# Routing of the experts brought forward, three quanta of expert weights placed among the first maxima, and the order of the row maxima changed, in an attention and mixture-of-experts kernel

## The chip, the cores and the metric

The kernel runs on the 8 cores of one Trainium2 chip. Two cores share one sequence of the batch of four: each takes the queries of its own 512 rows (64 of every 128), and both need all 1024 keys. The metric is the device time of the slowest core in microseconds (us); lower is better.

## The reference, cut to what matters

```
x: (4, 1024, 256), 16 heads of 64, 32 experts, 8 tokens for each expert
xn = layernorm(x)
q, k, v = xn @ Wq, xn @ Wk, xn @ Wv;  q, k = rope(q), rope(k)
attn = softmax(causal(q k^T / 8));  a = (attn v) @ Wo + bo
probs = softmax(xn @ gate_w.T + gate_b, over the tokens)      # a column for each expert
vals, idx = top_k(probs, 8 tokens of each expert)
merged[e] = sum_k vals[e,k] * xn[idx[e,k]]                    # one row for each expert
h[e] = gelu([merged[e], 1] @ w1[e]);  o[e] = [h[e], 1] @ w2[e]
f[token] += vals[e,k] * o[e]                                  # back to the 8 tokens
out = x + a + f
```

All of it is computed in 32 bits. Each core does all 32 experts for its sequence, so it reads all of w1 and w2, 64 pieces of 1 MB.

## The kernel before, in words

**Start.** x is normalised, turned and split into a high and a low part (`xT`), and the first fills (projections) run: `("k", 0, 0)`, `("q", 0, 0)`, `("k", 0, 1)` for pair 0, four of values, and `("k", 1, 0)`. A fill of k or q is followed by its rope: on DVE a shuffle and a product with `cos` (L753, L754), on POOL a product with `sin` and a sum (L441, L444), on ACT `high` and `again` (L569, L576), and on DVE `low` (L350), two products of 64x512 that read two SBUF operands.

**Routing.** `logits` (L1155) makes the gate's logits with tokens along the row. ACT's `scaled_logits` and DVE's `natural_logits` bring them from the core's own order of tokens (own rows first) to the natural order, which `largest` and `choose` need to find the top eight (`L`, `Lr`, `Ls` and `W` are views of the tile `OT`, so the profile calls them OT). ACT takes the exponential, POOL multiplies it with the mask of the chosen (L494), ACT multiplies with each half's gate scale (L652, L653), and POOL adds the halves back in the core's order (L502). PE then turns the gates with an identity (L1216), `merged` is made (L1223, L1236), and DVE's `experts_operand` (L809) spreads it into `mq`, the left operand of two experts. The maxima's first ten (`FIRST_SHARED`) are on PE and DVE ahead of the turn.

**Steps.** 8 pairs of heads (P) by 5 sets of key tiles (g) make 40 steps. In a step PE does: `scores` (L1056), the step's fill, one quantum of the experts, `values` (L1144) of the same step; ACT takes the exponential of the scores (L559, named acc for g = 0 and PT else), and POOL sums it into `acc`. At g = 0 PE also makes the sums of the pair before (L1094) into the bank `pM`, from which ACT's `copy_sums` (L600) takes them at the end of its own list of the step.

**Row maxima.** The softmax of pair P + 1 is shifted by a bound for each row, found in pair P: ten products `max` (m = 0 to 4, two heads, L1082) into the single bank `pM`, each read by DVE (L773 masked, L776 unmasked) before the next may overwrite it. The results of m = 0 and 1 go to `nm` directly, those of m = 2 to 4 to `parts`. After the last, (4, 1), DVE takes two minima of `parts` (L782, L784), PE turns `nm` (`shift`, L1087) and DVE writes it into `Q2` (L792), which the next pair's scores wait for. `NEXT_MAX` says at which g each maximum stands, and `places_of` where in a step: places 0, 1, 2 and 3 are before the scores, after them, after the fill, and after the quantum.

**Experts.** A quantum (layer, G, i) is two experts of one layer, 32 matmuls in 16 + 16 (L1129), each 16 on one 1 MB slot of a ring of four. SP issues the load of a slot when the quantum before on that slot is done (L429). A group G has two quanta of layer 1 and two of layer 2; `experts_hidden` (L818) adds the bias after the first two, ACT's Gelu follows (L666, with a table load ahead and one behind, for Exp), `turn` on PE (L1102) and on DVE (`hm`, L800, 128x1024) makes the operand of layer 2. The 32 quanta stand in steps 0 to 31, one in each:

```
QUANTUM = {q: n for n, q in enumerate(QUANTA)}
STEP_OF = QUANTUM
    _s = STEP_OF[2, _G, 0] - 1
    _early = STEPS[_s][1] == SETS - 1 and (_G == 0 or STEP_OF[2, _G - 1, 1] < _s)
    TURN_AT[STEPS[_s - _early]] = _G
GELU_AT = {STEPS[STEP_OF[1, G, 1] + 1]: G for G in range(GROUPS)}
```

So a Gelu follows one step after the second quantum of layer 1, and the turn one step before the first of layer 2. DVE's part of a quantum or a turn (L809, L818, L800) stands in its list of the step after.

## Time and profile before

| | before |
|---|---|
| median of 3 runs (lowest to highest) | 343.76 us (343.66 to 344.78) |
| the profiled execution: its own time, its span | 343.06 us, 341.2 us (slowest of 8 cores, 337.0 to 341.2) |
| PE, DVE busy, share of the span | 84%, 74% |
| ACT, POOL busy, share of the span | 49%, 50% |
| DMA read from HBM | 74.58 MB, 220 GB/s over the span |

The profiled execution's time is 1.86 us more than its span, and 0.7 us less than the median of the runs shown. PE is a pipelined engine, so its busy share says that it was seldom without work, not that it ran at its peak. Steps are best told apart by the exponentials of ACT, one in each: the start of exp(P, g) is where the scores of that step were ready.

### The profile page before, as it was taken

To read this page: it belongs to the slowest core of one execution; us is meant where nothing else is said; L and a number is where in the kernel's file an instruction comes from. 1 tells how busy PE (TensorE), PEld (TensorE's weight loads), DVE (VectorE), ACT (ScalarE), POOL (GpSimd) and SP (SyncE) were. 2 spreads that over 40 slices of the span, in tenths; PEclk is the share of its full clock that TensorE was granted. 3 is DMA by queue.
4 is the path that set the end of the run, shared out by engine and by line. 5 is a ranking of instruction groups with operands and counts; after the bars stand their busy time and mean duration, and the time that the engine had idled before them with its cause. 6 is when DMAs were issued, how large, how long until landed. Compare 5 with 4: busy or idle time off the path is not lost.

```text
span 341.2 us, 6333 instructions; the slowest of 8 cores (337.0 to 341.2 us)
## 1 busy us (share of the span) xinstructions
PE 287.2 (84%) x2332; PEld 191.9 (56%) x2332; DVE 252.8 (74%) x464; ACT 166.4 (49%) x232; POOL 169.4 (50%) x136
## 2 busy tenths in 40 slices
PE   8498189769799979979878988998999889849995
PEld 8487145347456645646446644674466446625883
...
GB/s 160 209 111 284 193 0 63 184 282 278 269 277 256 294 292 261 305 337 323 341 334 240 328 328 291 307 294 333 291 302 305 301 307 61 45 1 2 0 2 61
DMA packets 13422, 75.52 MB, mean 221 GB/s; under 512 B 1744, under 2 KB 2896, under 8 KB 5072
## 3 DMA queue, kind: packets, MB, share of 16 engines
...
q14 instruction: 10, 0.08, 0.1%
HBM read 74.58 MB, written 0.52 MB: 220 GB/s over the span
## 4 chain that ended last, share of the span: by engine, by line
PE 47%; DVE 29%; DMA 11%; issue 6%; ACT 5%; POOL 1%; ACTq 0%; DVEq 0%
PE pX L1129 10%; DMA ring<-in_w 9%; PE pO L1144 6%; PE pM L1082 6%; PE pB L1056 5%; PE pF L1031 5%; DVE K L350 4%; DVE pM L773 4%; PE pF L1019 4%; PE pA L1056 3%; DVE rcp L850 2%; DMA xn<-in_xp 2%; DVE hm L800 2%; PE pF L1182 2%; DVE Q L350 2%
## 5 line engine op out<-in xcount | busy, mean ns | idle before, releaser
L463 POOL TENSOR_TENSOR acc<-acc,PT 128x896 f32<-128x896 f32 (+6 forms) x56 | 77.2, 1378 | 101.6 <-ACT PT L559 99.4
L773 DVE CUSTOM_DVE_ANT_0 pM<-pM,mask 128x256 f32<-128x256 f32 (+1 forms) x58 | 32.4, 559 | 28.8 <-PE pM L1082 28.7
L441 POOL TENSOR_TENSOR swap<-swap,sin 128x512 f32<-128x512 f32 x23 | 29.5, 1281 | 46.2 <-DVE swap L753 46.2
L1082 PE MATMUL pM<-K,Q 128*128 128x256 f32 (+1 forms) x101 | 35.6, 400 | 19.3 <-issue 5.9
L559 ACT ACTIVATE PT<-pA 128x1024 f32<-128x1024 f32 (+1 forms) x16 | 14.7, 917 | 56.5 <-PE pA L1061 51.6
L1031 PE MATMUL pF<-xT,wqk 128*128 128x512 f32 x132 | 37.0, 417 | 4.0 <-DVE hm L800 4.0
L1082 PEld LDWEIGHTS pM<-K,Q 128*128 128x128 f32 x101 | 17.9, 202 | 30.2 <-issue 14.7
L559 ACT ACTIVATE PT<-pB 128x1024 f32<-128x1024 f32 (+1 forms) x16 | 14.7, 919 | 40.3 <-PE pB L1061 40.3
L1129 PE MATMUL pX<-ring,hm 128*32 128x256 f32 x512 | 31.2, 382 | 3.2 <-DVE gh L818 1.7
L444 POOL TENSOR_TENSOR rot<-rot,swap 128x512 f32<-128x512 f32 x23 | 32.8, 1426 | 1.8
L1129 PE MATMUL pX<-ring,mq 128*32 128x256 f32 x512 | 32.3, 393 | 1.5 <-DMA ring<-in_w 1.5
L1144 PE MATMUL pO<-PT,V 128*64 128x448 f32 (+6 forms) x224 | 31.8, 399 | 0.9 <-ACT PT L559 0.9
L350 DVE TENSOR_TENSOR K<-rot,K 64x512 fp32r<-64x512 f32 x30 | 29.4, 979 | 1.3 <-ACT K L569 0.7
L1031 PEld LDWEIGHTS pF<-xT,wqk 128*128 128x128 f32 x132 | 24.6, 198 | 9.9 <-DVE hm L800 5.5
L1056 PE MATMUL pB<-Q,K 128*128 128x448 f32 (+7 forms) x128 | 25.1, 336 | 2.7 <-DVE Q L792 2.7
L776 DVE TENSOR_REDUCE parts<-pM 128x1 f32<-128x256 f32 (+1 forms) x43 | 21.8, 507 | 6.9 <-PE pM L1082 6.9
L850 DVE RECIPROCAL rcp<-rcp 128x128 f32<-128x128 f32 x28 | 25.5, 933 | 0.2
L1056 PEld LDWEIGHTS pB<-Q,K 128*128 128x128 f32 x128 | 21.0, 202 | 7.2 <-issue 6.3
L1144 PEld LDWEIGHTS pO<-PT,V 128*64 128x64 f32 x224 | 13.3, 136 | 20.6 <-issue 16.5
L1129 PEld LDWEIGHTS pX<-ring,hm 128*32 128x32 f32 x512 | 15.0, 109 | 16.5 <-issue 4.7
L1056 PE MATMUL pA<-Q,K 128*128 128x512 f32 (+7 forms) x128 | 23.9, 325 | 0.1
L1129 PEld LDWEIGHTS pX<-ring,mq 128*32 128x32 f32 x512 | 15.4, 113 | 15.1 <-issue 7.1
...
## 6 DMA issues: line engine op xcount, KB each, us to landing
...
```

The lines of the kernel that those rows point to most:

```text
L350: return dve.tensor_tensor(rest[(head(to),) + at], rot_of(ROPE[f])[head(h), :], first[(head(h),) + at].bitcast(F32), ALU.subtract)
L441: pool.tensor_tensor(turned, turned, table(sin, f), ALU.mult).then_inc(sin_done, 1)
L444: pool.tensor_tensor(rot_of(r), rot_of(r), swap_of(r), ALU.add).then_inc(rot_done, 1)
L463: pool.tensor_tensor(a, a, exps_of(P, g)[:, :, at:at + tile_width(j)], ALU.add).then_inc(acc_done, 1)
L559: act.activation(exps_of(P, g)[:, :, 0:w], bank_of(n)[:, :, 0:w], ACT.Exp, scale=SCALE).then_inc(exp_done, 1)
L773: op = dve.tensor_tensor_reduce(scores, scores, mask[:, BANK - w:BANK], -1.0, -USED, ALU.add, ALU.min, dst)
L850: dve.reciprocal(rcp[:, q], rcp[:, q]).then_inc(rcp_done, 1)
L1031: mm = pe.matmul(shaped(bank, f), wqk[:, hw, k, z * P128:(z + 1) * P128], src, start=(a == 0), stop=(a == 3 * KT - 1))
L1056: pe.matmul(bank[:, h, at:at + w], keys[:, P % 2, h, k], queries[:, P % 2, h, OWN * j:], start=(a == 0 and at == 0), stop=False)
L1082: mm = pe.matmul(bank[:, at:at + w], Q1[:, pair % 2, h, i * P128:(i + 1) * P128], K1[:, pair % 2, h, k0:k0 + w], start=True, stop=True)
L1129: mm = pe.matmul(bank[32 * j:32 * j + E, :], left, right, start=(n == 0 and u == 0 and c == 0), stop=(u == 1 and c == 1), skip_group_check ...
L1144: mm = pe.matmul(pO[h * DH:(h + 1) * DH, OWN * j:], V[:, P // 2 % 2, j, col], exps_of(P, g)[:, h, at:at + tile_width(j)], start=(g == 0), ...
```

## The change

1. The gates stay unscaled and unordered until PE turns them. ACT's Exp writes to a new view `Lx`, DVE multiplies by the mask (`gates`, instead of POOL), and makes `scaled_ident`, two 32x32 identities scaled by the gates' halves; PE turns with three small matmuls for each of 8 tiles in place of one. ACT's two scalings are halved in size and moved behind the first ropes, POOL's two sums become one that makes `own_gates`.
2. The routing comes first in every engine's list: the turn of the gates, `merged` and the first operands stand ahead of the first maxima.
3. Quanta 0, 1 and 2 stand among the ten first maxima; the other 29 in `LATER_STEPS`, which are steps 0 to 34 without 5, 10, 15, 20, 25 and 30, the g = 0 steps of pairs 1 to 6. `GELU_AT` and `TURN_AT` follow from that.
4. The maxima of the next pair come in the order m = 0, 2, 3, 4, 1; the last two results go to `nm` directly, `parts` is a table of 2 x 2 x 3 padded with -3e38, and one TENSOR_REDUCE takes the minima ahead of the last maximum. The last maximum, (1, 1), stands ahead of the scores of g = 4 (place 0), the shift stays at place 2. For pair 7 the maxima use `pM` alone, where before some used `pX`.
5. 40 warming matmuls instead of 28.

```diff
-STEP_OF = QUANTUM
+FIRST_QUANTA = QUANTA[:3]
+LATER_STEPS = [s for s in range(len(STEPS) - SETS) if s % SETS or not s]
+STEP_OF = dict(zip(QUANTA[len(FIRST_QUANTA):], LATER_STEPS))
...
-NEXT_MAX = {0: [], 1: [(0, 0), (0, 1), (1, 0)], 2: [(1, 1), (2, 0), (2, 1)], 3: [(3, 0), (3, 1), (4, 0)], 4: [(4, 1)]}
+NEXT_MAX = {0: [], 1: [(0, 0), (0, 1), (2, 0)], 2: [(2, 1), (3, 0), (3, 1)], 3: [(4, 0), (4, 1), (1, 0)], 4: [(1, 1)]}
...
     elif g == SETS - 1:
-        items = [None] + items
+        items = items[:1] + [None] + items[1:]
...
-            return pX if x[:2] == ("max", PAIRS - 1) and x[2] >= 2 and x[3] else pM
+            return pM
...
-            pool.wait_ge(ex_done, 1)
-            pool.tensor_tensor(L, L, Ls, ALU.mult).then_inc(masked, 1)
...
-                    if (m, h) == (4, 1):
+                    if (m, h) == ((1, 0) if pair else (4, 1)):
 
                         dve.wait_ge(shared_read, SHARED[x] + 1)
-                        dve.tensor_tensor(parts[:, :, 3:4], parts[:, :, 3:4], parts[:, :, 6:7], ALU.min).then_inc(part_min, 1)
-                        dve.wait_ge(part_min, pair + 1)
-                        dve.tensor_tensor(nm[:, :].rearrange("p (h r) -> p h r", h=2)[:, :, 2:4], parts[:, :, 2:4],
-                                          parts[:, :, 4:6], ALU.min).then_inc(nm_done, 1)
+                        dve.tensor_reduce(nm[:, :].rearrange("p (h r) -> p h r", h=2)[:, :, 2:4], parts[:, :, :, :], AX_X,
+                                          ALU.min).then_inc(nm_done, 1)
...
+                dve.wait_ge(route, 6)
+                dve.tensor_tensor(scaled_ident[:, :, :], ident[:, 0:E].unsqueeze(1).to_broadcast([P128, 2, E]),
+                                  half_gate[:, :].unsqueeze(2).to_broadcast([P128, 2, E]), ALU.mult).then_inc(route, 1)
+
+            def gates():
+
+                dve.tensor_tensor(W, Lx, Ls, ALU.mult).then_inc(w_ready, 1)
...
+            for x in FIRST_SHARED[:2]:
+                shared(x)
+            quantum(FIRST_QUANTA[0], 0)
+            quantum(FIRST_QUANTA[0], 1)
+            for x in FIRST_SHARED[2:4]:
+                shared(x)
+            quantum(FIRST_QUANTA[1], 0)
+            quantum(FIRST_QUANTA[1], 1)
+            for x in FIRST_SHARED[4:10]:
+                shared(x)
+            quantum(FIRST_QUANTA[2], 0)
+            quantum(FIRST_QUANTA[2], 1)
+            shared(("shift", 0))
```

How this moves instructions is seen at three places. The first is PE at the end of the start, from the maxima to the first scores (L1056): before.

```order
L1082 MATMUL pM<-K,Q 128x512
L1082 MATMUL pO<-K,Q 128x512
L1216 MATMUL pX<-ident,OT 128x32 x8
L1087 MATMUL pM<-ident,nm 128x128
L1223 MATMUL pX<-xn,hm 32x256 x8
L1056 MATMUL pA<-Q,K 128x512 x4
```

The same place in the change, from the matmuls of merged (L1242) on.

```order
L1242 MATMUL pM<-quarters,hm 128x32 x2
L1093 MATMUL pM<-K,Q 128x256 x2
L1093 MATMUL pO<-K,Q 128x256 x2
L1141 MATMUL pX<-ring,mq 32x256 x16
L1093 MATMUL pM<-K,Q 128x512
L1093 MATMUL pO<-K,Q 128x512
L1141 MATMUL pX<-ring,mq 32x256 x16
...
L1093 MATMUL pM<-K,Q 128x512
L1093 MATMUL pO<-K,Q 128x512
L1141 MATMUL pX<-ring,mq 32x256 x16
L1099 MATMUL pM<-ident,nm 128x128
L1068 MATMUL pA<-Q,K 128x512 x4
```

Three quanta (L1141) now stand between the maxima (L1093), the third directly ahead of the shift (L1099), which the first scores wait for.

The second is ACT at the g = 0 step of pair 5, from the exponential of g = 0 (acc) to that of g = 1 (PT): before.

```order
L559 ACTIVATE acc<-pB 128x1024
L569 ACTIVATE Q<-rot 64x512 x2
L576 ACTIVATE Q<-rot 64x512 x2
L532 ACTIVATE wqk<-qk_raw 128x512
L600 ACTIVATE rcp<-pM 128x512
L559 ACTIVATE PT<-pA 128x1024
```

And in the change.

```order
L556 ACTIVATE acc<-pB 128x1024
L566 ACTIVATE Q<-rot 64x512 x2
L573 ACTIVATE Q<-rot 64x512 x2
L664 ACT_TABLE_LOAD
L664 ACTIVATE gh<-gh 128x256
L529 ACTIVATE wqk<-qk_raw 128x512
L597 ACTIVATE rcp<-pM 128x512
L556 ACT_TABLE_LOAD
L556 ACTIVATE PT<-pA 128x1024
```

The Gelu and its two table loads now stand in this step, ahead of the copy of the sums (L600 before, L597 now); the same holds for pairs 1 to 6.

The third is DVE at g = 4 of pair 4, from the last reciprocal of g = 3 to `low`: before.

```order
L850 RECIPROCAL rcp<-rcp 128x128
L800 TENSOR_TENSOR hm<-pF,own_expert 128x1024
L773 ISA pM,parts<-pM,mask 128x512
L773 ISA parts 128x1
L782 TENSOR_TENSOR parts<-parts 128x2
L784 TENSOR_TENSOR nm<-parts 128x2x2
L809 TENSOR_TENSOR mq<-mT,own_expert 128x128
L753 STREAM_SHUFFLE swap<-pF 128x512
L754 TENSOR_TENSOR rot<-pF,cos 128x512
L792 TENSOR_TENSOR Q<-pM,sel 64x512 x2
L350 TENSOR_TENSOR K<-rot,K 64x512 x2
```

And in the change, from the minimum of `parts` (L784), which stands at the end of g = 3.

```order
L784 TENSOR_REDUCE nm<-parts 128x2x2
L850 RECIPROCAL rcp<-rcp 128x128
L775 ISA pM,nm<-pM,mask 128x512
L775 ISA nm 128x1
L809 TENSOR_TENSOR mq<-mT,own_expert 128x128
L751 STREAM_SHUFFLE swap<-pF 128x512
L752 TENSOR_TENSOR rot<-pF,cos 128x512
L792 TENSOR_TENSOR Q<-pM,sel 64x512 x2
L352 TENSOR_TENSOR K<-rot,K 64x512 x2
```

Between the last maximum (L773 before, L775 now) and the shift's product (L792) the two minima are gone, and so is the turn's product (L800), which now stands at g = 1 of the pair.

## Rows read from the trace of the kernel before

**Rows 1.** Windows: us, busy PE, PEld, DVE, ACT, POOL, PEclk, DMA share, GB/s.
```profile
36.00:51.80 15.80, 9.16 (x37) 4.49 (x36) 14.39 (x32) 4.04 (x6) 7.23 (x5) 0.51 0.16 66
95.40:276.70 181.30, 162.01 (x1489) 103.60 (x1488) 142.73 (x254) 93.73 (x130) 91.71 (x70) 0.99 0.95 301
```
**Rows 2.** Timeline of ACT: exponentials that open pairs 0, 1, 4, 5, 6, 7.
```profile
53.84 1.03 ACT L559 ACTIVATE acc<-pA 128x1024 f32<-128x1024 f32 x1 [12.96 <-PE pA L1061]
...
95.35 1.03 ACT L559 ACTIVATE acc<-pB 128x1024 f32<-128x1024 f32 x1 [1.46 <-PE pB L1061]
...
205.94 1.03 ACT L559 ACTIVATE acc<-pA 128x1024 f32<-128x1024 f32 x1 [0.74 <-PE pA L1061]
...
242.07 1.02 ACT L559 ACTIVATE acc<-pB 128x1024 f32<-128x1024 f32 x1
...
276.73 1.02 ACT L559 ACTIVATE acc<-pA 128x1024 f32<-128x1024 f32 x1 [0.83 <-PE pA L1061]
...
309.75 1.02 ACT L559 ACTIVATE acc<-pB 128x1024 f32<-128x1024 f32 x1 [2.24 <-PE pB L1061]
```
**Rows 3.** Timeline of ACT: exponentials of pair 4 at g = 1, 3 and 4.
```profile
214.24 1.03 ACT L559 ACTIVATE PT<-pB 128x1024 f32<-128x1024 f32 x1 [0.65 <-PE pB L1061]
...
228.02 1.02 ACT L559 ACTIVATE PT<-pB 128x1024 f32<-128x1024 f32 x1 [3.43 <-PE pB L1061]
233.79 0.60 ACT L559 ACTIVATE PT<-pA 128x512 f32<-128x512 f32 x1 [4.75 <-PE pA L1061]
```
**Rows 4.** Timeline, pair 4 at g = 0: ACT's Gelu and sums, PE's next maximum.
```profile
209.58 1.28 ACT L666 ACT_TABLE_LOAD   x1
210.87 0.42 ACT L666 ACTIVATE gh<-gh 128x256 f32<-128x256 f32 x1
...
211.71 0.58 ACT L600 ACTIVATE rcp<-pM 128x512 f32<-128x512 f32 x1
...
212.34 0.51 PE L1082 MATMUL pM<-K,Q 128*128 128x256 f32 x2 [1.23 <-ACT rcp L600]
```
**Rows 5.** Waits: us in total, times, longest us.
```profile
PE pM L1087 <- DVE nm L784: 11.2, 7, 3.8
```
**Rows 6.** Timeline, pair 1 at g = 4: minima, POOL, fill, shift, quantum.
```profile
124.97 1.53 PE L1031 MATMUL pF<-xT,wqk 128*128 128x512 f32 x6
...
126.77 1.26 POOL L449 TENSOR_TENSOR OT<-OC,rcp 128x512 f32<-128x512 f32 x1
126.87 1.19 DVE L784 TENSOR_TENSOR nm<-parts 128x4 f32<-128x4 f32 x1
...
128.20 0.30 PE L1087 MATMUL pM<-ident,nm 128*128 128x128 f32 x1 [1.70 <-DVE nm L784]
128.43 1.93 PE L1129 MATMUL pX<-ring,hm 128*32 128x256 f32 x32
129.30 1.39 DVE L792 TENSOR_TENSOR Q<-pM,sel 64x512 fp32r<-64x512 f32 x2
```
**Rows 7.** Timeline of PE, pair 3 at g = 1: a fill behind a turn.
```profile
178.40 1.69 PE L1019 MATMUL pF<-wv,xT 128*128 128x256 f32 x12 [0.39 <-DVE hm L800]
```
**Rows 8.** Timeline of DVE, pair 0 at g = 2.
```profile
73.16 2.40 DVE L350 TENSOR_TENSOR K<-rot,K 64x512 fp32r<-64x512 f32 x2 [0.68 <-ACT K L569]
```
**Rows 9.** Timeline of DVE in the start, and the first scores on PE.
```profile
29.34 1.22 DVE L844 TENSOR_TENSOR OT<-OT 128x1024 f32<-128x1024 f32 x1
...
35.44 2.00 DVE L857 TENSOR_TENSOR half_gate<-half,rtotal 128x2 f32<-128x2 f32 x1
37.47 3.40 DVE L350 TENSOR_TENSOR K<-PT,K 64x512 fp32r<-64x512 f32 x2
40.91 0.43 DVE L773 CUSTOM_DVE_ANT_0 pM<-pM,mask 128x256 f32<-128x256 f32 x1
...
51.74 1.99 PE L1056 MATMUL pA<-Q,K 128*128 128x512 f32 x4
```
**Rows 10.** The ring's loads (L429): time from issue to landing.
```profile
DMA to landing us min/median/max: 5.9/9.3/16.8
```

151 lines of the change are left out of this document (80 added, 71 removed).

## The prediction

> **What bounds the kernel now.** I read four views, in this order. First the windows by stage: over pairs 1 to 5, 181.3 us of the 341.2 us span, PE is busy for 162.0 us, DVE for 142.7, and the DMA engines for 0.95 of the time at 301 GB/s [rows 1]. So PE leads there, the stream of expert weights is close behind, and neither says alone what a removed piece is worth. At the end of the start, 36.0 to 51.8 us, it is otherwise: DVE is busy for 14.4 of 15.8 us, PE for 9.2 at a granted clock of 0.51, the lower of its two levels (1.2 GHz), and the DMA share is 0.16. DVE sets the pace, and the ring, full with four slots, stands still.
>
> Second, the exponentials in ACT's timeline. Pair 0 takes 95.35 - 53.84 = 41.51 us, pairs 1 to 5 take 276.73 - 95.35 = 181.38 us, pair 6 takes 33.02 us, and from its end to the span's end are 31.45 us [rows 2]. I take pair 4 as the pattern: 36.13 us, of which g = 0 takes 8.30, g = 1 and 2 together 13.78, g = 3 5.77 and g = 4 8.28 us [rows 2, 3].
>
> Third, which wait ends last in the two steps that the change touches most. At g = 0 of pair 4 PE's next maximum starts at 212.34, 1.23 us after PE was ready, right behind ACT's copy of the sums, which ends at 212.29. ACT did not wait for the sums: its list held the exponential, `high` and `again`, a table load, the Gelu and a weight cast without a gap to speak of, 6.4 us from the exponential at 205.94 [rows 2, 4]. At g = 4 of pair 1 the fill ends at 126.50, but the shift starts at 128.20: PE waits 1.70 us for the second minimum. That one takes 1.19 us for four elements, and ends at 128.06, as POOL's product does at 128.03 [rows 6]. Seven such waits take 11.2 us of PE, the longest 3.8 us [rows 5].
>
> Fourth, the ring's loads take 5.9 to 16.8 us from issue to landing, 9.3 us in the median [rows 10].
>
> **The change, part by part.**
>
> *Start.* The first maximum is read at 40.91, right behind the `low` of ("k", 0, 1), which took 3.40 us beside POOL's products [rows 9]. That `low` now comes after the fourth maximum, and the scale of the gates no longer stands behind POOL's mask product (2.00 us for two elements, of which I take off 1.8) [rows 9]. Ahead of the first read now come the mask product (1.22 us, as the 128x1024 product of [rows 9]), two 256-wide copies of 0.4, one of 64 of 0.2, two operands of 0.3 and the small scaled identity of 0.2; these are estimates by width from the same row. Together 40.9 - 3.4 - 1.8 + 3.1 = 38.8 us. From that read to the first scores are 10.83 us before [rows 9]; in it now come the `low` (1.4 us, undisturbed as POOL's work is over), two operands and a bias (1.0 us): scores at 52.0. PE's part is less certain. Quantum 0 follows the first two maxima, 39.2 to 41.1; each quantum takes 1.93 us at the full clock [rows 6]. Its two slots are then loaded again and land at 41.1 + 9.3 = 50.4, so quantum 2 ends at 51.4, and since it stands ahead of the shift, the shift (0.3), its product on DVE (1.39) [rows 6] and so the scores come at 53.1 and not at 52.0. The scores took 1.99 us at the lower clock [rows 1, 9]. PE now works through the start, so I give them 1.3 us, and the exponential starts at 54.4: **+0.6 us**. The bounds: -1.5 (loads in 5.9 us, 52.0 holds) to +7.5 (loads in 16.8 us). The three quanta themselves, 5.8 us of PE, are covered by DVE's maxima. The gates' 24 small matmuls in place of 8, and 12 more warming matmuls, lie in time in which PE waits for DVE or for x.
>
> *Pair 0.* It keeps five quanta. At g = 2 the maxima (3, 0) and (3, 1) stand where (2, 0) and (2, 1) stood, and need `low` of ("k", 1, 1), which ends at 75.56 [rows 8]. PE used to do a quantum meanwhile, now it waits: +1.6 us. At g = 4 the turn's product, as wide as the 1.22 us one of [rows 9], and the bias and operand (0.7 us) leave DVE's list, and the wait for the minima goes: -2.2 us. **-0.6 us**, with bounds of -2 and +2.
>
> *Pairs 1 to 5, g = 0.* Each loses a quantum, 1.93 us of PE. I take nothing for it. The Gelu now stands in this step of pairs 1 to 6, and ACT's list from the exponential to the copy of the sums is the one of pair 4, 6.4 us, whatever PE does [rows 4]. PE waits 1.2 + 1.9 us for it instead of 1.2. The step stays at 8.3 us. In pairs without a Gelu there (1, 2, 3 and 5), its table load and itself, 1.7 us [rows 4], even take time that was not taken. What the quantum gives is eaten by the Gelu's place.
>
> *g = 1 and 2.* The turn's product on DVE now stands behind the first maximum of g = 1, as in pair 3, where the fill began 0.65 us after the exponential and so 0.39 us late [rows 7]; with a maximum behind it later too I take +0.55 us. Pair 4 had neither there.
>
> *g = 3 and 4.* The last maximum stands before the scores, so its time moves from g = 4 to g = 3 and costs nothing. The minimum is taken ahead of it, off the path. What is late next is the rope and the shift's product: after the fill DVE needs the rope, about as long as the product behind it, and that product, 1.39 us [rows 6]: 2.8 us in all, after which the next scores may start. In pair 1 the product ended 130.69 - 126.50 = 4.2 us after the fill [rows 6]: -1.4. The turn leaves this step (0.45 us of wait, as the 0.39 of [rows 7]), and so does the Gelu's table load ahead of the next exponential, worth between 0 and its 1.28 us [rows 4], of which I take 0.55: -2.4 us together. Against it stands the operand (L809) in DVE's list of g = 4, which reads two SBUF operands. If it meets a POOL product, it waits as the minimum did, up to 1.3 us [rows 6]; I take 0.45, a third of it.
>
> The pattern pair becomes 36.13 + 0.55 - 2.4 + 0.45 = 34.7 us; five make 173.5 instead of 181.4: **-7.9 us**. In this are the few waits for the ring that pairs 2 and 3 had, since now four quanta, 8.4 MB, are needed in a pair instead of ten and a half: 242 GB/s, well under the 301 shown [rows 1].
>
> *Pair 6* gets two more quanta (3.9 us), at g = 2 to 4, where the longest wait for the minima stood (3.8 us) [rows 5]; DVE's list, now with one more turn, ends about as it did. **0 us**, from -1.5 to +3. *Pair 7*: its first scores followed that wait at the lower clock; now a quantum stands there: **-0.5 us**.
>
> Sum: 0.6 - 0.6 - 7.9 + 0 - 0.5 = -8.4 us. The profiled execution took 343.06 us; 334.7 by it. Its time lies 0.7 us under the median of the runs shown, so I forecast **335.4 us** against 343.76. Adding the bounds of the parts, its own range is 331 to 340.
>
> The minimum in its new form reads one SBUF operand, where the old ones read two and ended with POOL's product [rows 6]. By the Trainium skill (SBUF — State Buffer, Who interferes with whom) a tensor_reduce never contends with GpSimd on this chip, while a tensor_tensor with both inputs in SBUF does; by that rule the new minimum takes 0.2 us, by the row of the old one up to 1.2, and the trace agrees with the second half of the rule. The sum is the same by both, since the last maximum hides it.
>
> The table load is followed by the Gelu 0.01 us after its end [rows 4]. The Trainium skill (ScalarE: Activation LUTs, What ACT_TABLE_LOAD costs) gives a switch a drain of 1.38 us on top; by it each g = 0 step would be 1.4 us longer and the sum 6 x 1.4 = 8 us worse, a change that brings nothing. The trace does not agree here, and I stay with the row.
>
> **The rivals.**
>
> *PE is what binds g = 0 (chance 0.08).* Then the five quanta taken out count in full, 5 x 1.93 = 9.7 us more: 325.7 us. For it speaks PE's busy share, 162 of 181 us [rows 1]; against it that PE already waited for ACT in the one pair whose g = 0 has the new list [rows 4].
>
> *DVE's small products meet POOL (0.17).* The operand at g = 4 waits its full 1.3 us in six pairs: 7.8 us, less the 2.2 taken already: +5.6, 341.0 us. For it: four elements took 1.19 us [rows 6]. Against: the operand comes 1 us earlier than the old minimum, and DVE has that much slack before the fill ends.
>
> *The ring comes too late for the start (0.08), which makes it slower.* Quantum 2 stands ahead of the shift in PE's queue, so a late load holds the first scores, and with them all engines. It starts to cost at a landing 8 us after issue. At 16.8 us [rows 10] it costs 7.5 us there, and as four loads are then queued at once, the quanta of pair 0 wait some 2 us more: 335.4 + 9.5 = 344.9 us. The point from which this is slower than before is a landing of about 17 us. For it: with all cores loading, such times are seen. Against: the engines stand still until then, and four slots need 14 us at 301 GB/s [rows 1], the second of them only 7.
>
> That the change does not do what it says is no case: the lists of instructions show the order.
>
> **How the numbers follow.** The forecast has 0.67. A measurement of this kernel can tell a change of about 0.3%, 1.0 us, from none. Faster by more: the forecast, the first rival, and the second but for its tail, 0.88. Within: 0.05, from the tails of the last two. Slower: 0.07, the third. The range, 330.5 to 341.5 us, holds the forecast and most of the second rival and leaves out the first, the third and some tail, 0.2 in all.
>
> **What would show it.** The first scores near 53 us, with quanta between the maxima at full clock, and quantum 2 waiting at most 2 us for its slots. Every g = 0 step of pairs 1 to 5 near 8.3 us with PE idle 3 us behind ACT's copy of the sums. No wait of the shift for the minimum. The g = 4 steps near 6 us, and DMA share near 0.8 in pairs 1 to 5. The forecast is wrong if g = 0 is under 7 us, if g = 4 stays above 7, or if the first exponential starts after 57 us.

## The result, and the profile after

The changed kernel takes 346.84 us, the kernel before beside it 342.29 us: a ratio of 1.0124, with a 95% interval of 1.0092 to 1.0156. It is slower by 1.2%, where 335.4 us was forecast. Some executions have cores at a lower granted clock (near 0.88 or below) and take longer; in the group of the first four experiments below that holds for all those of the kernel before (346.8 us in place of 342.3), so the ratios of that group are about 1.3% too low to be set beside 1.0124, and e4 has none. The profiled execution took 346.84 us, its span 344.9 us, on core 0. The spans of the cores, with their granted clocks (fastest and slowest core shown):

```profile
core 0: 344.9 us, clock 0.920
...
core 4: 336.6 us, clock 0.948
```

The exponentials that open pairs 0, 1, 2, 5, 6 and 7 in ACT's timeline of core 0 (line 559 of before is 556 now):

```profile
64.16 1.03 ACT L556 ACTIVATE acc<-pA 128x1024 f32<-128x1024 f32 x1 [10.07 <-PE pA L1073]
...
107.72 1.03 ACT L556 ACTIVATE acc<-pB 128x1024 f32<-128x1024 f32 x1 [2.92 <-PE pB L1073]
...
142.21 1.03 ACT L556 ACTIVATE acc<-pA 128x1024 f32<-128x1024 f32 x1 [1.02 <-PE pA L1073]
...
245.66 1.03 ACT L556 ACTIVATE acc<-pB 128x1024 f32<-128x1024 f32 x1 [1.00 <-PE pB L1073]
...
280.41 1.03 ACT L556 ACTIVATE acc<-pA 128x1024 f32<-128x1024 f32 x1 [1.01 <-PE pA L1073]
...
314.81 1.02 ACT L556 ACTIVATE acc<-pB 128x1024 f32<-128x1024 f32 x1 [0.46 <-PE pB L1073]
```

Set beside [rows 2], slowest core against slowest core, the difference of 3.7 us in span is made up like this: start 64.16 - 53.84 = +10.3, pair 0 43.56 - 41.51 = +2.1, pairs 1 to 5 172.69 - 181.38 = -8.7, pair 6 34.40 - 33.02 = +1.4, and from there to the end 30.09 - 31.45 = -1.4. So the middle became as short as was forecast, and its gain was spent before it began. On core 6 of before the middle is longer than on the others; by medians of the eight cores it goes from 179.2 to 173.5 us, the first exponential from 53.4 to 62.5, pair 0 from 41.6 to 42.4.

This is PE's timeline in the start, on core 0:

```profile
30.12 2.85 PE L1031 MATMUL pA<-wv,xT 128*128 128x256 f32 x12 [2.52 <-ACT V L581]
32.89 0.63 PE L1226 MATMUL pM<-scaled_ident,OT 32*128 32x32 f32 x2
33.46 0.37 PE L1228 MATMUL pM<-scaled_ident,OT 32*64 32x32 f32 x4
33.76 0.40 PE L1226 MATMUL pM<-scaled_ident,OT 32*128 32x32 f32 x2
...
37.76 0.42 PE L1228 MATMUL pM<-scaled_ident,OT 32*64 32x32 f32 x4
38.11 2.93 PE L1031 MATMUL pB<-wv,xT 128*128 128x256 f32 x12
40.97 1.94 PE L1236 MATMUL pM<-xn,hm 128*32 128x256 f32 x16
42.83 2.14 PE L1043 MATMUL pF<-xT,wqk 128*128 128x512 f32 x6
44.81 0.53 PE L1242 MATMUL pM<-quarters,hm 128*128 128x32 f32 x4
45.80 0.47 PE L1093 MATMUL pM<-K,Q 128*128 128x256 f32 x2 [0.47 <-issue]
```

From the turn to the first maximum PE has no gap but one of 0.47 us: up to there it is the bound. Behind it PE waits again, 1.77 us ahead of the fourth pair of maxima (53.34) and 1.65 us for the shift's product (61.94). The small matmuls of the turn (three for a tile; the program's 24 are 48 records, two for each) fill 32.89 to 38.18, 5.3 us; behind them come the fill of v04, the merge of the tokens, the fill of k10 and the quarters, and only then the first maximum. The profile's windows of core 0 show what clock PE had, and that the DMA engines moved next to nothing from 38 to 44 us:

```profile
33.00:38.00 5.00, 5.00 (x48) 4.32 (x48) 0.00 (x0) 3.11 (x5) 4.26 (x5) 0.84 0.63 257
38.00:44.00 6.00, 6.00 (x35) 4.25 (x34) 2.22 (x4) 2.85 (x5) 0.74 (x1) 0.51 0.00 1
...
56.00:64.00 8.00, 6.35 (x41) 2.79 (x40) 4.80 (x11) 0.00 (x0) 1.40 (x2) 0.50 0.95 294
108.00:281.00 173.00, 156.99 (x1328) 105.87 (x1328) 129.76 (x244) 91.14 (x128) 93.03 (x70) 0.95 0.75 253
```

DVE, which set the pace before [rows 1], did nothing from 33 to 38 us. The last row covers the middle: DMA share 0.75, as forecast.

The middle's two places. At g = 0 of pair 4, where [rows 4] showed a wait of 1.23 us:

```profile
214.74 1.28 ACT L664 ACT_TABLE_LOAD   x1
216.03 0.42 ACT L664 ACTIVATE gh<-gh 128x256 f32<-128x256 f32 x1
...
216.88 0.58 ACT L597 ACTIVATE rcp<-pM 128x512 f32<-128x512 f32 x1
...
217.51 0.50 PE L1093 MATMUL pM<-K,Q 128*128 128x256 f32 x2 [2.68 <-ACT rcp L597]
217.85 2.38 PE L1068 MATMUL pB<-Q,K 128*128 128x448 f32 x8
```

PE waits 2.68 us, close to the 3.1 foreseen (1.2 + 1.9), and then computes the scores in 2.38 us, at half clock. The minimum, a tile's row with the smallest, median and longest time in ns, answers to [rows 6]:

```profile
L784 DVE TENSOR_REDUCE nm<-parts x8: 165/166/167, 57.1 to 307.4; 128x4 f32<-128x12 f32 x8
```

### The profile page after: what moved, and what is told of

It is laid out like the page before. It is cut to its first block, busy times and chain, and to the rows that moved or that the text cites. A ratio compares the mean times of both kernels' runs of the same rounds, so it can differ in the third digit from the quotient of the medians.

```text
span 344.9 us, 6462 instructions; the slowest of 8 cores (336.6 to 344.9 us)
## 1 busy us (share of the span) xinstructions
PE 301.0 (87%) x2396; PEld 207.5 (60%) x2396; DVE 236.9 (69%) x458; ACT 165.5 (48%) x232; POOL 163.9 (48%) x134
## 4 chain that ended last, share of the span: by engine, by line
PE 59%; DVE 15%; ACT 10%; issue 10%; POOL 2%; DMA 2%; ACTq 0%; DVEq 0%; POOLq 0%
PE pX L1141 11%; PE pM L1093 8%; PE pO L1156 6%; PE pF L1031 6%; PE pA L1068 6%; PE pF L1043 6%; PE pB L1068 5%; DVE K L352 3%; DVE Q L792 3%; ACT L664 2%; DMA xn<-in_xp 2%; PE pF L1194 2%; ACT Q L566 2%; DVE rcp L850 2%; POOL acc L465 1%
## 5 line engine op out<-in xcount | busy, mean ns | idle before, releaser
L465 POOL TENSOR_TENSOR acc<-acc,PT 128x896 f32<-128x896 f32 (+6 forms) x56 | 75.9, 1355 | 108.0 <-ACT PT L556 105.5
L1093 PE MATMUL pM<-K,Q 128*128 128x256 f32 (+1 forms) x105 | 38.6, 418 | 26.6 <-ACT rcp L597 15.6
L775 DVE CUSTOM_DVE_ANT_0 pM<-pM,mask 128x256 f32<-128x256 f32 (+1 forms) x60 | 33.9, 565 | 39.2 <-PE pM L1093 39.0
L1093 PEld LDWEIGHTS pM<-K,Q 128*128 128x128 f32 x105 | 20.0, 217 | 36.6 <-ACT rcp L597 16.7
L446 POOL TENSOR_TENSOR rot<-rot,swap 128x512 f32<-128x512 f32 x23 | 33.3, 1449 | 1.8
L1141 PE MATMUL pX<-ring,mq 128*32 128x256 f32 x512 | 33.1, 402 | 0.0
L1141 PE MATMUL pX<-ring,hm 128*32 128x256 f32 x512 | 32.7, 398 | 0.0
L778 DVE TENSOR_REDUCE parts<-pM 128x1 f32<-128x256 f32 (+1 forms) x45 | 22.6, 502 | 9.9 <-PE pM L1093 9.9
L1068 PE MATMUL pA<-Q,K 128*128 128x512 f32 (+7 forms) x128 | 25.4, 340 | 2.8 <-DVE Q L792 2.8
L1068 PEld LDWEIGHTS pA<-Q,K 128*128 128x128 f32 x128 | 22.3, 208 | 6.6 <-issue 5.3
L1068 PEld LDWEIGHTS pB<-Q,K 128*128 128x128 f32 x128 | 22.3, 208 | 6.3 <-issue 5.0
L1141 PEld LDWEIGHTS pX<-ring,mq 128*32 128x32 f32 x512 | 15.4, 114 | 15.1 <-issue 7.3
```

Of the source, the lines that this page charges most:

```text
L446: pool.tensor_tensor(rot_of(r), rot_of(r), swap_of(r), ALU.add).then_inc(rot_done, 1)
L465: pool.tensor_tensor(a, a, exps_of(P, g)[:, :, at:at + tile_width(j)], ALU.add).then_inc(acc_done, 1)
L775: op = dve.tensor_tensor_reduce(scores, scores, mask[:, BANK - w:BANK], -1.0, -USED, ALU.add, ALU.min, dst)
L1068: pe.matmul(bank[:, h, at:at + w], keys[:, P % 2, h, k], queries[:, P % 2, h, OWN * j:], start=(a == 0 and at == 0), stop=False)
L1093: mm = pe.matmul(bank[:, at:at + w], Q1[:, pair % 2, h, i * P128:(i + 1) * P128], K1[:, pair % 2, h, k0:k0 + w], start=True, stop=True)
L1141: mm = pe.matmul(bank[32 * j:32 * j + E, :], left, right, start=(n == 0 and u == 0 and c == 0), stop=(u == 1 and c == 1), skip_group_check ...
```

## The experiments

Each was run beside the kernel before on the same chip. That kernel's median was 346.8 us in the first group (the first four below) and 342.6 to 345.8 in the later ones, so ratios are compared within a group, and stages across them, by the length of each stage: the time of the first exponential, and the lengths of pair 0, of pairs 1 to 5 and of pair 6, each the median of the eight cores in the profiled execution.

| kernel | first exp | pair 0 | pairs 1-5 | pair 6 | median us | ratio to before (95%) |
|---|---|---|---|---|---|---|
| before | 53.4 | 41.6 | 179.2 | 33.2 | 342.3 | 1 |
| the change | 62.5 | 42.4 | 173.5 | 33.3 | 346.8 | 1.0124 (1.0092-1.0156) |
| e1 shift first | 60.9 | 42.6 | 173.1 | 33.3 | 345.6 | 0.9962 (0.9941-0.9984) |
| e2 fills first | 60.7 | 43.0 | 172.5 | 33.7 | 344.8 | 0.9966 (0.9941-0.9991) |
| e3 no swap | 56.8 | 42.7 | 173.5 | 33.3 | 342.6 | 0.9878 (0.9835-0.9921) |
| e4 maxima alone | 52.9 | 44.4 | 173.8 | 34.7 | 345.7 | none |
| e0 change again | 63.4 | 42.6 | 173.5 | 33.3 | 348.4 | 1.0153 (1.0106-1.0200) |
| e5 maxima back | 63.0 | 38.0 | 176.7 | 34.2 | 348.7 | 1.0176 (1.0137-1.0215) |
| e6 gelu later | 62.8 | 42.6 | 171.0 | 33.3 | 346.3 | 1.0111 (1.0057-1.0165) |
| e9 start alone | 59.7 | 41.6 | 174.2 | 35.5 | 345.8 | 1.0114 (1.0059-1.0169) |
| e12 reduce alone | 53.4 | 40.8 | 173.9 | 33.9 | 338.2 | 0.9841 (0.9716-0.9966) |
| e13 stacked | 60.4 | 43.5 | 173.2 | 33.3 | 345.0 | 1.0057 (1.0013-1.0100) |
| e11 gelu at 3 | 63.2 | 43.5 | 169.2 | 34.3 | 344.5 | 1.0056 (1.0020-1.0092) |
| e8 maxima mended | 53.0 | 41.1 | 176.2 | 30.7 | 336.9 | 0.9823 (0.9712-0.9934) |
| e14 mended change | 60.8 | 38.5 | 170.4 | 33.8 | 339.3 | 0.9905 (0.9873-0.9937) |
| e15 reduce, turn first | 53.3 | 41.2 | 174.4 | 30.1 | 334.7 | 0.9761 (0.9681-0.9841) |
| e16 pair 0 old order | 62.2 | 39.6 | 173.4 | 33.3 | 344.0 | 1.0027 (0.9992-1.0062) |
| e17 no swap, no quanta | 55.7 | 41.8 | 173.3 | 35.4 | 342.3 | 0.9945 (0.9903-0.9987) |
| e18 filler | 65.5 | 42.6 | 173.3 | 34.0 | 351.8 | 1.0230 (1.0139-1.0321) |

### The start

**e0, the change once more**, as it is.

> The change itself once more, as the measure for the other kernels of this group. Theory (the start lost 5 to 10 us, pairs 1 to 5 won 8): 1.00 to 1.015 of the kernel before, with the first exponential at 58.5 to 64 us on all cores and pairs 1 to 5 at 34.5 us each. Rival (the loss in the start was the chance of one execution): a first exponential near 55 us and a ratio near 0.98.

First exponential 59.0 to 65.4 us on the eight cores, ratio 1.0153: the loss is no chance of one execution.

**e3, one matmul for a tile.** It leaves out the part of the gates that comes from the other half of the tokens.

```diff
-pe.matmul(pM[:, t * E:(t + 1) * E], W[0:E, t * P128:(t + 1) * P128], scaled_ident[0:E, 0, :], start=True, stop=False)
-for u in range(2):
-    mm = pe.matmul(pM[u * OWN:(u + 1) * OWN, t * E:(t + 1) * E], gates[:, t, 1 - u, :], scaled_ident[0:E, 1, :],
-                   start=False, stop=True)
+mm = pe.matmul(pM[:, t * E:(t + 1) * E], W[0:E, t * P128:(t + 1) * P128], scaled_ident[0:E, 0, :], start=True, stop=True)
```

> The change with one matmul for each of the 8 tiles of the gates instead of three; this leaves out the part of the gates that comes from the other order of the halves, so the experts' sum is another. Theory: the 24 small matmuls take 4.6 to 5.3 us on the path, 16 of them 0.3 us for two: 2.4 to 2.7 us earlier first maxima, and as much in the time. Rival (they are covered): no difference to the change, 1.012.

First exponential 56.8 us in place of 62.5: 5.7 us earlier, twice what was expected. PE's timeline of its core 0, where the clock stayed at full:

```profile
28.88 1.69 PE L1031 MATMUL pA<-wv,xT 128*128 128x256 f32 x12 [2.52 <-ACT V L581]
30.50 1.97 PE L1226 MATMUL pM<-scaled_ident,OT 32*128 32x32 f32 x16
32.39 1.69 PE L1031 MATMUL pB<-wv,xT 128*128 128x256 f32 x12
...
37.50 0.47 PE L1093 MATMUL pM<-K,Q 128*128 128x256 f32 x2 [0.47 <-issue]
...
51.42 1.15 PE L1068 MATMUL pA<-Q,K 128*128 128x512 f32 x4 [1.65 <-DVE Q L792]
```

On this core the forecast's chain holds: first maximum on PE at 37.5 (read forecast at 38.8), scores at 51.4 (53.1), exponential at 52.7 (54.4). The turn takes 1.97 us instead of 5.3 (4.6 where the 48 records ran at full clock, as on core 0 of e1). On the other cores the clock fell to half in places and the exponential came at up to 60.8: the fill of v04 took 2.93 us on cores 3, 4 and 6, 1.7 on the others. So the cost of the turn has two parts: its own length, 2.6 us more at full clock and 3.3 on core 0, and a clock that is lower behind it.

**e18, filler matmuls** around the turn, to tell whether idleness brings the lower clock.

```diff
+for i in range(16):
+    pe.matmul(pM[:, 3 * P128:4 * P128], ident[:, :], ident[:, :], start=True, stop=True)
+fill(FIRST_FILLS[5])
...
 for t in range(NT):
+    pe.matmul(pM[:, 3 * P128:4 * P128], ident[:, :], ident[:, :], start=True, stop=True)
```

> The change with matmuls that compute nothing of use: 16 of 128 columns ahead of the fill of v02, where PE waits for ACT's copy of v (2.5 us), and one of 128 columns ahead of each tile of the gates' turn. Theory (PE falls to its lower clock because the wait and the small matmuls keep it almost idle): granted clock near 1 from 33 to 44 us on most cores, the fill of v04 at 1.7 us instead of 2.9, first maximum 1 to 3 us earlier, first exponential 1 to 3 us earlier. Rival (the filler costs its own 1 to 2 us and the clock falls all the same): the same start as the change, or a later one.

A miss. The windows of its core 0 (PE busy, granted clock, DMA share, GB/s):

```profile
28.00:33.00 5.00, 5.00 (x46) 1.00 0.92 292
33.00:38.00 5.00, 5.00 (x45) 1.00 0.75 286
38.00:44.00 6.00, 6.00 (x32) 0.51 0.00 0
```

On this core the filler kept the clock at full until 38 us, and the fill of v02 ran at full rate on all eight, but the turn now lasted 8.5 to 10.3 us and the clock fell to half during or behind it as before; the v04 fill took 2.93 us on all eight cores. The first exponential came 3 us later. PE had been busy, by the profile, all the time; small matmuls did not hold the clock, and matmuls of 128 columns between them did not either. What would have held it stays open.

**e13, the turn in 8 matmuls over 64 partitions**, with nothing left out: DVE writes the gates to partitions 0 to 31 and those of the other half to 32 to 63.

```diff
-dve.tensor_tensor(W, Lx, Ls, ALU.mult).then_inc(w_ready, 1)
+dve.tensor_tensor(Lr[0:E], Lx[0:E], Ls[0:E], ALU.mult)
+for u in range(2):
+    op = dve.tensor_tensor(halves(Lr[E:2 * E])[:, :, u, :], halves(Lx[E:2 * E])[:, :, 1 - u, :],
+                           halves(Ls[E:2 * E])[:, :, 1 - u, :], ALU.mult)
...
+mm = pe.matmul(pM[:, t * E:(t + 1) * E], Lr[0:2 * E, t * P128:(t + 1) * P128], scaled_ident[0:2 * E, 0, :], start=True, stop=True)
```

> The change, with the gates' turn in 8 matmuls over 64 partitions instead of 24 over 32: DVE writes the gates and, below them, those of the other half (two more products), PE multiplies with the two scaled identities one below the other. Nothing is left out. Theory (the 16 small matmuls more cost the start their own time and the clock behind them): first exponential 3 to 6 us earlier than in the change, at 57 to 59 us, 0.982 to 0.992 of the change's time. Rival (the two products on DVE and the later rope cost as much): the same time as the change.

60.4 us: 2.1 us won, less than expected and less than e3's 5.7. The turn took 3.6 us on seven cores, as in e3 on the cores where the clock was at half, and 2.1 on one; DVE needed 3.5 us for the three products (on core 6 2.26 and 1.28), and the fill of v04 took 2.9 us on seven cores again.

**e1, the shift ahead of quantum 2; e2, the fills of v04 and k10 ahead of the turn.**

```diff
+shared(("shift", 0))
 quantum(FIRST_QUANTA[2], 0)
 quantum(FIRST_QUANTA[2], 1)
-shared(("shift", 0))
```

```diff
-for f in FIRST_FILLS[1:6]:
+for f in FIRST_FILLS[1:]:
     fill(f)
 ...
-fill(FIRST_FILLS[6])
 ...
-fill(FIRST_FILLS[7])
```

(e2 also moves ACT's copies of v forward.)

> The change with the shift ahead of quantum 2 on PE. Theory: the first scores come as much earlier as the shift waited behind quantum 2, 2.4 to 2.7 us (quantum 2 took 3.4 to 3.6 us at the lower clock), and the whole kernel 2.5 us: about 1.005 times before. Rival (the late first maxima alone matter, quantum 2 only moves behind the shift and is then waited for by DVE's list): no gain, 1.012.

> The change with the last two first fills ahead of the turn of the gates on PE, and ACT's copies of values ahead of high and again of the first k. Theory (PE's list ahead of the first maxima is the path): the wait of 2.5 us for ACT's copy is filled, and the 2.9 and 2.1 us of the two fills leave the path between the turned gates and the first maximum, of which the gates' own readiness takes back about 1: first maximum read 3 to 5 us earlier, time 3 to 4 us less than the change, about before's. Rival (the ring or DVE sets the start): first scores move under 1 us.

Both moved the first exponential by somewhat under 2 us, to 60.9 and 60.7, less than either expected. In the change quantum 2 ran at half clock, 3.64 us, in front of a shift whose minimum had been ready at 57.3 (core 0: quantum 56.2, shift 59.8); in e1 the shift is gone from behind it, but the quantum now stands in front of the scores. In e2 the first maximum came at 40.1 to 42.8 us, by medians 3.5 us earlier than in the change and so as expected, but quantum 0 then ran at half clock, 3.64 us on six of the cores in place of 1.93, and gave half of it back.

**e9, the new start alone**, without quanta in it and with the schedule and the order of the maxima of before; **e17, the same without the swap** (it leaves out what e3 leaves out).

```diff
-FIRST_QUANTA = QUANTA[:3]
-LATER_STEPS = [s for s in range(len(STEPS) - SETS) if s % SETS or not s]
-STEP_OF = dict(zip(QUANTA[len(FIRST_QUANTA):], LATER_STEPS))
+FIRST_QUANTA = []
+STEP_OF = QUANTUM
```

> The new order of the start alone: routing first, the gates normalised as PE turns them; no quantum in the start, the 32 quanta in steps 0 to 31, the GELUs and the maxima as before. Theory (the start is lost by the gates' turn and by what now stands on PE ahead of the first maxima, whatever the quanta): first exponential at 57 to 61 us instead of 53, 1.01 to 1.02 of the kernel before. Rival (the three quanta, at the lower clock and ahead of the shift, are the loss): first exponential at 53 to 55 us and 1.00.

> The new start alone, without its three quanta (they stand in the steps, as before) and with 8 small matmuls for the gates' turn; it leaves out the order of the other half of the tokens in the gates. Theory (losses of the start add up: 16 small matmuls and the clock behind them 5 to 6 us, the quanta 3 us): first exponential at 53 to 55 us, the start of before. Rival (the longer list on PE ahead of the first maxima is a loss of its own): 56 us or later.

59.7 and 55.7 us, against 62.5 in the change and 56.8 in e3. The quanta are worth 2.8 us where the turn is long (e9), 1.1 where it is short (e17 against e3); 16 small matmuls and what follows from them 4.0 to 5.7. Without both the start is still 2.3 us behind the one of before, with the first maximum on PE at 39.0 to 43.6 us against 33.8 to 35.4: the rival of e17's expectation, the longer list on PE ahead of it, is half right, its place in the range (53.6 to 58.1 us) depending on the clock a core got. No run isolates that list.

### Pair 0, and the order of the maxima

**e16, pair 1's maxima in the old order** (they are taken in pair 0), all else as in the change.

```diff
-maxima = {1: NEXT_MAX[1][:2], 2: NEXT_MAX[1][2:] + NEXT_MAX[2]}.get(g, maxima)
+maxima = {1: OLD_MAX[1][:2], 2: OLD_MAX[1][2:] + OLD_MAX[2]}.get(g, OLD_MAX[g])
...
```

> The change with the maxima of pair 1, taken in pair 0, in the order of before; those of pairs 2 to 7 as in the change. Theory (at g = 2 of pair 0 the maxima (3, 0) and (3, 1) wait for the last low part of K, and the quantum behind them runs at the lower clock): g = 2 falls from 12.1 to 8.4 us, g = 4 grows by 0.3, pair 0 at 38 us, 3.5 to 4.5 us and 1.0 to 1.3 % faster than the change. Rival: the stall only moves to g = 4, whose minimum is last again, and the gain is under 2 us.

The change's g = 2 in pair 0, PE on core 0, and the same place of e16:

```profile
86.77 0.77 PE L1093 MATMUL pM<-K,Q 128*128 128x256 f32 x2 [3.74 <-DVE K L352]
87.46 3.64 PE L1141 MATMUL pX<-ring,hm 128*32 128x256 f32 x32
```

```profile
80.80 0.49 PE L1096 MATMUL pM<-K,Q 128*128 128x512 f32 x1 [0.85 <-DVE nm L778]
81.22 1.93 PE L1144 MATMUL pX<-ring,hm 128*32 128x256 f32 x32
```

The wait of 3.74 us for `low` of ("k", 1, 1) is the one that the forecast named; it did not count that the quantum behind such a wait runs at the lower clock, 1.7 us more here and 3.23 to 3.64 us long on the eight cores. With the old order g = 2 takes 8.6 us instead of 12.1, pair 0 39.6 instead of 42.4, and the kernel stands at 1.0027 of before. The change alone gave 1.0124 and 1.0153.

**e5, the old order in all pairs**, the minimum in its new form.

```diff
-NEXT_MAX = {0: [], 1: [(0, 0), (0, 1), (2, 0)], 2: [(2, 1), (3, 0), (3, 1)], 3: [(4, 0), (4, 1), (1, 0)], 4: [(1, 1)]}
+NEXT_MAX = {0: [], 1: [(0, 0), (0, 1), (1, 0)], 2: [(1, 1), (2, 0), (2, 1)], 3: [(3, 0), (3, 1), (4, 0)], 4: [(4, 1)]}
...
```

> The change with the maxima of the next pair in the order of before, the last one and the minimum at g = 4 again. Theory (the reordered maxima give the 8 us of pairs 1 to 5): g = 4 steps back at 8 us from 5.6, g = 3 unchanged, 352 us, 1.02 of the change. Rival (the quanta taken out of g = 0 give it): pairs 1 to 5 stay near 34.5 us and the time at that of the change within 1 us.

Half a miss: g = 4 went to 6.3 us, not to 8, and pairs 1 to 5 to 176.7. With the 4.4 us won back in pair 0 the total is the change's. So the order is worth 3.2 us in the middle and costs 4.4 in pair 0, and something else than the order had brought g = 4 down.

### What the middle's gain is made of

**e12, the kernel before with the single reduction alone.**

```diff
-dve.tensor_tensor(parts[:, :, 3:4], parts[:, :, 3:4], parts[:, :, 6:7], ALU.min).then_inc(part_min, 1)
-dve.wait_ge(part_min, pair + 1)
-dve.tensor_tensor(nm[:, :].rearrange("p (h r) -> p h r", h=2)[:, :, 2:4], parts[:, :, 2:4], parts[:, :, 4:6], ALU.min).then_inc(nm_done, 1)
+dve.tensor_reduce(nm[:, :].rearrange("p (h r) -> p h r", h=2)[:, :, 2:4], parts[:, :, :, :], AX_X, ALU.min).then_inc(nm_done, 1)
...
```

(The table `parts` with its padding comes with it, as in the change.)

> The kernel before with one edit: the two small minima of a pair are one reduction over 12 elements, in the old order of the maxima. Theory, formed after the last group (the gain of pairs 1 to 5 is that of the minimum, which no longer reads two SBUF operands, and not of the order): g = 4 of pairs 0 to 5 falls by about 1.1 us each, the minimum takes 0.2 us instead of 1.19, ratio to before 0.978 to 0.985. Rival (the order is needed for it, as the shift waits for DVE's last maximum): g = 4 falls by 0.5 us or less, ratio over 0.99.

As expected: 173.9 us for pairs 1 to 5, and 0.9841 of before, though with a wide interval (0.9716 to 0.9966). The gain in the middle, 5.3 us, is as large as the change's 5.7. What the minimum meets on POOL can be read from two places. In the kernel before, the second minimum of pair 0 (core 6) found POOL idle, where the one of pair 1 in [rows 6] met a product:

```profile
88.68 0.17 DVE L784 TENSOR_TENSOR nm<-parts 128x4 f32<-128x4 f32 x1
```

The reduction of e12 at g = 4 of pair 1 (core 6) had a product on POOL under way:

```profile
125.83 1.30 POOL L463 TENSOR_TENSOR acc<-acc,PT 128x512 f32<-128x512 f32 x1 [1.08 <-ACT PT L560]
...
126.26 0.17 DVE L787 TENSOR_REDUCE nm<-parts 128x4 f32<-128x12 f32 x1
```

On core 6 of before, the old second minimum took 0.17 us both times that POOL did nothing, and 1.18 or 1.19 us all six times that a product of POOL ran. The reduction took 0.17 us every time, with a product of POOL running in seven of its eight uses in e12 and in the change.

**e4, the kernel before with the reordered maxima and the reduction; e8, the same with pair 1's maxima in the old order and, on DVE, `low` of the last K behind turn 7.**

e4 is the diff's `NEXT_MAX`, `places_of`, `parts`, `pM` for `pX` and minimum on the kernel before; e8 has e16's edit and this one besides:

```diff
 turn(TURN_AT[STEPS[s - 1]])
+if s == 30:
+    for f in fills_before(29):
+        if f in ROPE:
+            low(f)
...
-for f in fills_before(s) if P or not g else []:
+for f in fills_before(s) if (P or not g) and s != 29 else []:
```

> The kernel before with part 4 of the change alone: the order of the maxima, the single minimum ahead of the last one, and the place before the scores. Theory (the start loses the time, the reordered maxima win it): the wait of the shift for the minima, 11.2 us in seven places, goes; what DVE's rope and product leave of it is 1.4 us in each of six pairs, and pair 0 loses 1.6 us at g = 2: 7 us faster than before, about 335 us, exponentials of pair 0 at g = 0 still near 53.8. Rival (the gain of pairs 1 to 5 came from the quanta taken out of g = 0): 2 us or less faster, 340 or more.

> The kernel before with the reordered maxima and the single reduction for pairs 2 to 7, pair 1's maxima in the old order, and the rounding of the last low part of K behind the product of turn 7 on DVE. Theory: pair 0 back at 41.5 us, pair 6 back at 33 us, pairs 1 to 5 as in the kernel with the maxima alone (173.5), in all 5 to 6 us under the kernel before, 0.982 to 0.986. Rival: the order adds nothing to the single reduction, so that the two kernels with the start of before have the same time.

e4 was to be 7 us faster than before; the median span of its cores went from 338.7 to 336.9 us, 1.8 us. Its middle, 173.8 us, is e12's: where g = 0 keeps its quantum, the order adds nothing to the reduction. Pair 0 shows the loss of the change's g = 2 (12.5 us). Pair 6 shows one that the change hides, PE and DVE at g = 0 on core 0:

```profile
270.98 2.44 DVE L350 TENSOR_TENSOR K<-rot,K 64x512 fp32r<-64x512 f32 x2
273.45 1.23 DVE L803 TENSOR_TENSOR hm<-pF,own_expert 128x1024 f32<-128x1024 f32 x1
```

```profile
274.73 1.86 PE L1034 MATMUL pF<-xT,wqk 128*128 128x512 f32 x6 [2.39 <-DVE hm L803]
276.52 3.34 PE L1131 MATMUL pX<-ring,hm 128*32 128x256 f32 x32
```

The turn's product stands behind a `low` of 2.44 us, and PE, which waits for it, comes back at the lower clock: 3.34 us for a quantum. e8 takes the `low` behind it and pair 6 falls from 34.7 to 30.7 us. Its middle, 176.2, is longer than expected: pairs 1 and 2 take 1.1 and 1.4 us more than in e4, most of it at g = 0 (1.1 and 0.7 us). The cause stays open.

**e6, the GELUs one step later; e11, those of pairs 1 to 5 at g = 3.**

```diff
-GELU_AT = {STEPS[STEP_OF[1, G, 1] + 1]: G for G in range(1, GROUPS)}
+GELU_AT = {STEPS[STEP_OF[1, G, 1] + 1 + (G > 1)]: G for G in range(1, GROUPS)}
```

```diff
-GELU_AT = {STEPS[STEP_OF[1, G, 1] + 1]: G for G in range(1, GROUPS)}
+GELU_AT = {STEPS[STEP_OF[1, G, 1] + 1 + 3 * (1 < G < 7)]: G for G in range(1, GROUPS)}
```

> The change with each GELU of pairs 1 to 6 one step later, at g = 1. Theory (ACT's list of exponential, rounding, table load, GELU and cast sets g = 0 of 8.4 to 9.7 us): g = 0 falls by 1.3 to 1.7 us where the GELU stood (six times), less what it adds to g = 1, in all 4 to 8 us faster than the change. Rival (the list is only shifted, since g = 1 has its own copies of ACT in the path): g = 1 grows by as much, no difference.

> The change with the GELUs of pairs 1 to 5 at g = 3, where ACT has little else. Theory (ACT's list sets g = 0; one step later did not help only because g = 1 has a long list too): g = 0 at 6.7 us, g = 1 at 7.0 to 7.5, g = 3 grows by 0.5 to 1.2 us, in all 1 to 2 us a pair, 5 to 9 us faster than the change. Rival (PE's work sets the pair and the GELU costs the same wherever it stands): within 2 us of the change.

Both brought g = 0 from 9 us to 6.7: ACT's list does set that step. The gain in the middle, 2.5 and 4.3 us, is less than either expected. Both gave most of it back at g = 1, which went from 7.0 to 7.4 us up to 9.1 to 9.9 in pairs 2 to 4, in e11 too, where no GELU stands in it. PE of e11 on core 0, from g = 0 to g = 1 of pair 3:

```profile
178.34 0.50 PE L1093 MATMUL pM<-K,Q 128*128 128x256 f32 x2 [1.07 <-ACT rcp L597]
...
180.96 0.50 PE L1093 MATMUL pM<-K,Q 128*128 128x256 f32 x2 [0.76 <-DVE parts L778]
182.09 2.35 PE L1031 MATMUL pF<-wv,xT 128*128 128x256 f32 x12 [0.63 <-DVE hm L800]
...
184.80 2.62 PE L1141 MATMUL pX<-ring,hm 128*32 128x256 f32 x32
```

The removed quantum leaves three waits, 2.5 us in all, and behind them the fill takes 2.35 us instead of 1.6 and the quantum 2.62 instead of 1.93. The kernel before spends 6.9 + 7.3 us on g = 0 and 1 of pair 2, with the quantum in it; e11 6.7 + 9.9. What was taken out of g = 0 did not shorten the pair. The net gain of e11, 4.3 us in the middle, came nearly all from pairs 1 and 5, where g = 1 took 8.2 and 8.4 us.

### Versions

**e14, the change with all the mends of e13, e1, e2, e16 and e11. e15, the kernel before with e12's reduction and e8's `low` behind turn 7, nothing else.**

> The change with all of its weak places mended at once: the gates' turn in 8 matmuls over 64 partitions, the fills of v04 and k10 ahead of it, the shift ahead of the third quantum, the maxima of pair 1 in the old order, the GELUs of pairs 1 to 5 at g = 3. Theory (the losses are separate, each in its own place): first exponential at 57 to 58 us, pair 0 at 38 to 39 us, pairs 1 to 5 at 169 us, 334 us, 0.97 to 0.98 of the kernel before. Rival (the start is lost by PE's lower clock whatever stands in it): first exponential still at 60 us or later, and 0.985 or more.

> The kernel before with the single reduction for the minimum, and on DVE the last low part of K behind the product of turn 7 (nothing else). Theory (the start of before stays, the gain is the minimum's): first exponential at 53 us, pairs 1 to 5 at 174 us, pair 6 at 31 us, ratio to before 0.972 to 0.980, faster than the change by 3 to 4 %. Rival (what pair 6 wins at g = 0 it loses at g = 3 and 4, where DVE has its long list): pair 6 at 33 to 34 us, 0.983.

e14 wins in pair 0 and in the middle about what its parts had won, but in the start no more than each of its three mends alone: 60.8 us against 62.5 in the change, its rival's figure. Its rival's cause is only half of it. PE on core 0, behind a turn of 1.97 us:

```profile
37.05 1.85 PE L1240 MATMUL pM<-xn,hm 128*32 128x256 f32 x16 [2.32 <-DVE hm L901]
...
40.41 1.06 PE L1245 MATMUL pM<-quarters,hm 128*128 128x32 f32 x4 [1.51 <-DVE hm L905]
```

The turn ran at full clock on all eight cores, but PE then waited 2.3 us and 1.4 to 2.2 us for two copies that stand late in DVE's list, behind the third product of e13 (1.78 us on core 0) and a `low` (3.00 us). So the first maximum came at 40.1 to 42.8 us, as in e2: with PE's list shortened, DVE's was the bound again. Behind it quantum 0 (3.64 us on six cores) and quantum 2 (3.64 on all) are at half clock. So three mends of some 2 us each do not add up to 6 us. e15 is the fastest kernel of the study, 334.7 us, 0.9761 of before (0.9681 to 0.9841) and so some 3.6% under the change. Its g = 4 of pair 1 on core 0, to set beside [rows 6]:

```profile
123.83 1.56 PE L1038 MATMUL pF<-xT,wqk 128*128 128x512 f32 x6
...
124.82 0.17 DVE L787 TENSOR_REDUCE nm<-parts 128x4 f32<-128x12 f32 x1
125.22 0.27 PE L1094 MATMUL pM<-ident,nm 128*128 128x128 f32 x1
125.42 1.93 PE L1136 MATMUL pX<-ring,hm 128*32 128x256 f32 x32
...
126.77 1.39 DVE L795 TENSOR_TENSOR Q<-pM,sel 64x512 fp32r<-64x512 f32 x2
```

The last maximum is still read behind the fill's start, and the shift follows the fill at once.

## Why the prediction was wrong

**Start, +0.6: this step failed, by 8 to 10 us** (+9.1 by medians, +10.3 on the slowest cores; the first exponential started after 57 us on all eight, one of the signs named). "The gates' 24 small matmuls in place of 8, and 12 more warming matmuls, lie in time in which PE waits for DVE or for x." They do not. The sum followed DVE's list to the first read and left PE's out. PE's own list ahead of the first maxima was longer than DVE's: after a wait of 2.52 us for ACT's copy of v it had a fill, the turn (5.3 us), two more fills, the merge and the quarters. On core 6 of before all fills were done by 33.0 us, ahead of a wait of 2.33 us for DVE, and the turn and the merge stood behind the maxima. By e17 and e9 the 16 small matmuls with what follows are 4.0 us (5.7 by e3), by the change and e9 the three quanta are 2.8 us, and the rest, 2.3 us (e17), I put down to the longer list, which no run isolates. The forecast gave the scores 1.3 us because "PE now works through the start": they took 1.17 us on five cores, but 1.62 on two and 2.05 on core 0. That is a second thing mis-sized, and it touches more than this term: [rows 1] had shown a clock of 0.51 in this very stretch, and I let the new work bring it back to full without a row for it. Quanta 0 and 1 did run at full clock (1.93 us), the fill of v04 (2.93 us on all eight cores) and quantum 2 (3.4 to 3.9 us) did not. Of the rival "ring too late" nothing was seen in this execution, where quantum 2 held up the shift by its length and not by its load; in e0, the same kernel, its second half waited 0.2 to 0.7 us for the ring on three cores, and in e18 up to 2.0 us.

**Pair 0, -0.6: the mechanism was named, the size was off.** +1.6 us at g = 2 measured +2.4 on the median core (9.7 to 12.1), and against e16, which has all else alike, +3.5. The rest of the pair is shorter by 1.6 us, of which g = 4, forecast at -2.2, gave 1.0 (8.55 to 7.52). The pair came out 0.8 us longer.

**Pairs 1 to 5, -7.9: right in size on the slowest cores (-8.7; 34.5 us a pair for 34.7), -5.7 by medians; several of its steps were off and one credited wrongly.** That the length fits is in part luck: in pair 4 the forecast had 8.3, 14.3 and 12.1 us for g = 0, g = 1 and 2, and g = 3 and 4, and the change has 9.5, 13.7 and 11.4 by medians. g = 0 is 8.5 to 9.7 us and not 8.3, as the scores behind PE's longer wait run at half clock. g = 4 is 5.6 us, as foreseen near 6. But the forecast let the order of the maxima and the removed wait stand in one sum, and e12 shows that the reduction alone gives as much. The new places of the quanta, with the Gelus and turns that follow them, cost 2.8 us (e5 against e12), and with them in place the order wins 3.2 (the change against e5): the two cancel. The place where I followed the Trainium skill (SBUF — State Buffer, Who interferes with whom), a tensor_reduce that never contends with GpSimd, holds: 165 to 167 ns in all eight, seven of them beside a product of POOL, where the old form took 1.19 us. I had written that the sum was the same by both; in e12, where no maximum stands behind the minimum, its new form is worth 5.3 us in the middle.

**The operand at g = 4**, taken at 0.45 us: it took 0.65 us at g = 4 of pairs 1 to 4, against 0.29 at the g = 0 behind. Its rival did not come true.

**Pair 6, 0, and pair 7, -0.5:** +0.1 and -0.9 by medians. Right in size.

The table load: in pair 4 the Gelu still follows 0.01 us behind it, so the row of the forecast held, and not the drain that the Trainium skill (ScalarE: Activation LUTs, What ACT_TABLE_LOAD costs) adds; it was not the cause of the longer g = 0.
